# Attention groups of two 256-edge pairs in place of four 128-edge tiles

**Profile.** The page is one execution under the profiler, slowest core; times in us unless marked ns, Lnnn a source line. Parts: engine busy times, 40 slices in busy tenths (PEclk is TensorE's granted clock), DMA queues, the critical chain, the costliest instruction groups (busy, mean ns, idle before and its releaser), DMA issues. The chain is left out here.

```text
span 11406.4 us, 153685 instructions
## 1 busy us (share of the span) xinstructions
PE 5903.8 (52%) x31516; PEld 5304.3 (47%) x31517; DVE 8095.7 (71%) x27541; ACT 2710.3 (24%) x8140; POOL 7007.9 (61%) x6962
## 2 busy tenths in 40 slices
PE   4444444444777777787754444444444444444441
PEld 4334433444777777777754333333334433333331
DVE  3766677666888888889876666666665666666666
ACT  0122222222555555555530111111110000000000
POOL 2777777775555555555530377777772377777772
PEclk7566665666888888888875555555555555555555
DMA  5666766664222222222230122222223122222223
GB/s 112 188 198 204 207 196 201 198 193 137 74 75 74 74 74 74 75 74 75 74 68 11 31 52 53 53 53 53 53 53 29 35 53 53 53 53 53 53 52 40
DMA packets 822248, 1006.99 MB, mean 88 GB/s; under 512 B 383064, under 2 KB 649908, under 8 KB 822135
## 3 DMA queue, kind: packets, MB, share of 16 engines
q0 software_dynamic: 276992, 682.58, 23.6%
q1 hardware_dynamic: 545143, 323.03, 9.9%
HBM read 754.65 MB, written 250.49 MB: 88 GB/s over the span
## 5 line engine op out<-in xcount | busy, mean ns | idle before, releaser
L1392 POOL DMA_INDIRECT c_g<-ltab,c_rec x3520 | 3346.8, 951 | 1983.5 <-issue 975.4
L1425 PE MATMUL c_psA<-c_g,c_hot 128*128 128x128 f32 x7040 | 1822.5, 441 | 2675.8 <-DVE c_hot L1470 2675.8
L1425 PEld LDWEIGHTS c_psA<-c_g,c_hot 128*128 128x128 f32 x7040 | 1567.7, 328 | 2930.6 <-DVE acc L1467 2863.7
L909 POOL DMA_INDIRECT a_g<-kvtab,a_row x1760 | 1728.5, 982 | 1423.1 <-ACT a_row L917 925.7
L512 POOL DMA_INDIRECT acc<-kvtab,ks x1664 | 1926.5, 1158 | 558.5 <-issue 504.1
L1445 DVE SCALAR_TENSOR_TENSOR c_junk<-iota,c_rec,regA 128x128 f32<-128x128 f32 x3520 | 1030.9, 349 | 1045.7 <-DMA c_g<-ltab,c_rec 1045.4
L576 PE MATMUL e_psE<-e_we,e_eaT 96*128 96x128 f32 x3328 | 740.2, 401 | 1316.1 <-ACT e_eaT L520 1303.2
L1467 DVE TENSOR_TENSOR acc<-acc,c_psA 128x128 f32 x3520 | 991.2, 282 | 544.2 <-issue 500.8
L576 PEld LDWEIGHTS e_psE<-e_we,e_eaT 96*128 96x128 f32 x3328 | 657.8, 298 | 1412.7 <-ACT e_eaT L520 1406.1
L1470 DVE TENSOR_SCALAR c_hot<-iota,c_rec,c_gate 128x128 f32<-128x128 f32 x3520 | 1220.5, 348 | 0.0
L1400 ACT COPY c_rec<-records 128x8 f32 (+1 forms) x880 | 173.0, 197 | 3979.1 <-DVE c_hot L1470 3967.5
(11 more groups left out here) (211 smaller groups left out, 9054.6 us busy)
## 6 DMA issues: line engine op xcount, KB each, us to landing
kvtab<-acc SPq DMA_DIRECT2D x208, 1024.0 KB, 5.4
c_g<-ltab,c_rec POOLq DMA_INDIRECT x3520, 2.5
e_rec<-in_edge_attr SPq DMA_DIRECT2D x103, 512.0 KB, 7.6
a_g<-kvtab,a_row POOLq DMA_INDIRECT x1760
acc<-kvtab,ks POOLq DMA_INDIRECT x1664
ltab<-s_trow SPq DMA_DIRECT2D x28, 451.5 KB
kvtab<-n_kv SPq DMA_DIRECT2D x14, 899.5 KB, 4.8
out<-x_res SPq DMA_DIRECT2D x1, 6208.0 KB
```

The source lines that it names most:

```text
L909: nc.gpsimd.indirect_dma_start(out=g[r][:, j, :], out_offset=None, in_=kvtab2, in_offset=bass.IndirectOffsetOnAxis(row[r][:, j:j + 1].bitc ...
L1392: nc.gpsimd.indirect_dma_start(out=g[r][:, j, :], out_offset=None, in_=ltab, in_offset=bass.IndirectOffsetOnAxis(rec[r][:, j, 0:1].bitcast ...
L1425: m = nc.tensor.matmul(psA[r][:, j * D:(j + 1) * D], hot[r % 2][:, j, :], g[r][:, j, 0:D], start=True, stop=True)
```

**Old kernel.**

| what | before |
|---|---|
| time, median of 3 (range) | 11406.74 us (11405.0 to 11413.23) |
| profiled execution: its time, its span | 11408.3 us, 11406.4 us |
| busy PE / DVE / ACT / POOL | 5903.8 / 8095.7 / 2710.3 / 7007.9 us |
| granted TensorE clock, mean | 0.635 |
| DVE adds into the accumulator (L1087) | 3520, 831.2 us busy, 280 ns each |
| DVE maximum over the turned scores (L1041) | 440, 533.3 us busy, 1212 ns each |
| GpSimd gathers of the attention (L909) | 1760, 1728.5 us busy, 982 ns each |
| convolution gathers (L1392), both layers | 3520, 3346.8 us busy, 951 ns each |

**Reference program.**

```python
q = (x @ Wq + bq)[dst].reshape(-1, HEADS, CH)
k = (x @ Wk + bk)[src].reshape(-1, HEADS, CH)
v = (x @ Wv + bv)[src].reshape(-1, HEADS, CH)
e = (edge_attr @ We).reshape(-1, HEADS, CH)      # edge_attr: 32 cosines of times, 64 messages
alpha = jnp.sum(q * (k + e), axis=-1) / math.sqrt(CH)
m = jax.ops.segment_max(alpha, dst, num_segments=N)
ex = jnp.exp(alpha - m[dst])
denom = jax.ops.segment_sum(ex, dst, num_segments=N)
a = ex / (denom[dst] + 1e-16)
out = jax.ops.segment_sum(((v + e) * a[:, :, None]).reshape(-1, HEADS * CH), dst, num_segments=N)
```

**Patch.** In the destination order every bucket is filled up to a multiple of 256 edges (a pair of tiles) instead of 128, so both tiles of a pair belong to one bucket. A group still holds four tiles of 128 edges, now as two pairs. Each pair has one entry in the bucket table, one maximum over 256 scores and head, one step of the running maximum, and one sum in PSUM to which both tiles' matmuls add, so that VectorE makes four additions into the accumulator for a group. The exponents stand one after each of the last three additions, and the reading of the bucket numbers stands ahead of the maximum. The bound on the number of tiles rises from 1,760 to 1,856, and so the groups from 440 to 464. The source order of the convolutions keeps its 1,760 tiles. The order's buffers, tables and decoding follow in size.

```diff
--- before.py
+++ after.py
...
+PAIR = 2 * P
+MAX_PAIRS = -(-((E + NB * (PAIR - 1)) // PAIR) // 8) * 8
+D_TILES = 2 * MAX_PAIRS
+D_QUADS = MAX_PAIRS // 2
+PTBL = MAX_PAIRS + 8
...
         def fill(k):
             us.then(nc.vector.tensor_copy(bins[:, 0, :], psS[:, 1024 + k * 512:1024 + k * 512 + NB]))
-            us.then(nc.vector.tensor_scalar(bins[:, 1, :], bins[:, 0, :], float(P - 1), None, ALU.add))
+            unit_size = (PAIR, P)[k]
+            us.then(nc.vector.tensor_scalar(bins[:, 1, :], bins[:, 0, :], float(unit_size - 1), None, ALU.add))
             us.then(nc.vector.tensor_copy(bins_i[:], bins[:, 1, :]))
-            us.then(nc.vector.tensor_scalar(bins_i[:], bins_i[:], 7, None, ALU.logical_shift_right))
+            us.then(nc.vector.tensor_scalar(bins_i[:], bins_i[:], (8, 7)[k], None, ALU.logical_shift_right))
             us.then(nc.vector.tensor_copy(bins[:, 1, :], bins_i[:]))
             us.then(nc.vector.memset(bins[:, 3, :], 0.0))
             us.then(nc.vector.tensor_tensor_scan(bins[:, 2, :], bins[:, 1, :], bins[:, 3, :], 0.0, ALU.add, ALU.add))
-            us.then(nc.vector.scalar_tensor_tensor(bins[:, 0, :], bins[:, 1, :], float(P), bins[:, 0, :], ALU.mult, ALU.subtract))
-            us.then(nc.vector.tensor_scalar(bins[:, 1, :], bins[:, 0, :], c["icol"][:, 0:1], None, ALU.is_gt))
+            us.then(nc.vector.scalar_tensor_tensor(bins[:, 0, :], bins[:, 1, :], float(unit_size), bins[:, 0, :], ALU.mult, ALU.subtract))
             us.then(nc.vector.tensor_scalar(bins[:, 3, :], c["iota"][:, 0:NB], float(P), float(-NONE), ALU.mult, ALU.add))
-            us.then(nc.vector.tensor_tensor(bins[:, 3, :], bins[:, 3, :], bins[:, 1, :], ALU.mult))
-            return nc.vector.tensor_scalar(keys[k][:, PAD0:PAD0 + NB], bins[:, 3, :], float(NONE), None, ALU.add)
+            for h in range(unit_size // P):
+                if h:
+                    us.then(nc.vector.tensor_scalar(bins[:, 0, :], bins[:, 0, :], float(-P), None, ALU.add))
+                us.then(nc.vector.tensor_scalar(bins[:, 1, :], bins[:, 0, :], c["icol"][:, 0:1], None, ALU.is_gt))
+                us.then(nc.vector.tensor_tensor(bins[:, 1, :], bins[:, 3, :], bins[:, 1, :], ALU.mult))
+                m = nc.vector.tensor_scalar(keys[k][:, PAD0 + h * NB:PAD0 + (h + 1) * NB], bins[:, 1, :], float(NONE), None, ALU.add)
+            return m
...
-    tmax = sb("tmax", [P, 4, HEADS])
-    mx = [sb(f"mx{k}", [P, 5, HEADS]) for k in range(2)]
-    old = sb("old", [P, 4, HEADS])
-    penq = [sb(f"penq{k}", [P, 4]) for k in range(4)]
-    dd = [sb(f"dd{k}", [P, 2, 4, HEADS]) for k in range(2)]
-    ex = [sb(f"ex{k}", [P, 2, 4, HEADS]) for k in range(2)]
+    tmax = sb("tmax", [P, 2, HEADS])
+    mx = [sb(f"mx{k}", [P, 3, HEADS]) for k in range(2)]
+    old = sb("old", [P, 2, HEADS])
+    penq = [sb(f"penq{k}", [P, 2]) for k in range(4)]
+    dd = [sb(f"dd{k}", [P, 6, HEADS]) for k in range(2)]
+    ex = [sb(f"ex{k}", [P, 6, HEADS]) for k in range(2)]
...
     def sums(i):
-        at = 512 * (i // 2) + (i % 2) * HEADS * HW
-        return psA[:, at:at + HEADS * HW]
-
-    TOTAL = QUADS + 2
+        return psA[:, 512 * i:512 * i + HEADS * HW]
+
+    TOTAL = D_QUADS + 2
...
             pe.wait_ge(hotT_ready, q + 1)
             wait_used(pe, qk_ready, q)
-            _, bs = nc.values_load_multi_w_load_instructions(brow[0:1, bass.ds(4 * q, 4)], engines=[mybir.EngineType.PE],
+            _, bs = nc.values_load_multi_w_load_instructions(brow[0:1, bass.ds(2 * q, 2)], engines=[mybir.EngineType.PE],
                                                              min_val=0, max_val=NB - 1, skip_runtime_bounds_check_because="the table is clamped to the last bucket")
             for j in range(4):
-                m = nc.tensor.matmul(psQ[:, j * D:(j + 1) * D], hotT[r][:, j * P:(j + 1) * P], q_all[:, bass.ds(bs[j], 1), :].rearrange("p o d -> p (o d)"),
+                m = nc.tensor.matmul(psQ[:, j * D:(j + 1) * D], hotT[r][:, j * P:(j + 1) * P], q_all[:, bass.ds(bs[j // 2], 1), :].rearrange("p o d -> p (o d)"),
                                      start=True, stop=True)
             m.then_inc(qg_ready, 1)
 
...
             if live(q - 1):
                 wait_used(pe, mx_ready, q)
                 for j in range(4):
-                    m = nc.tensor.matmul(psM[:, 2 * j:2 * j + 2], hotT[p][:, j * P:(j + 1) * P], mx[p % 2][:, j + 1, :], start=True, stop=True)
+                    m = nc.tensor.matmul(psM[:, 2 * j:2 * j + 2], hotT[p][:, j * P:(j + 1) * P], mx[p % 2][:, j // 2 + 1, :], start=True, stop=True)
                 m.then_inc(m_ready, 1)
             if live(q + 1):
                 query(q + 1, (r + 1) % 4)
...
                 wait_used(pe, tmax_ready, q)
                 for j in range(4):
                     for h in range(HEADS):
-                        m = nc.tensor.transpose(psX[:, (2 * j + h) * P:(2 * j + h + 1) * P], sc[:, j, h, :], c["ident"][:])
+                        m = nc.tensor.transpose(psX[:, ((j // 2 * 2 + h) * 2 + j % 2) * P:((j // 2 * 2 + h) * 2 + j % 2 + 1) * P], sc[:, j, h, :], c["ident"][:])
                 m.then_inc(sc_turned, 1)
             if live(q + 2):
                 turn_hot(q + 2, (r + 2) % 4)
             if live(q - 1):
                 wait_used(pe, wv_ready, q)
                 for j in range(4):
-                    m = nc.tensor.matmul(sums(j), hot[p][:, j, :], wv[p % 2][:, j, :, :].rearrange("p h w -> p (h w)"), start=True, stop=True)
+                    m = nc.tensor.matmul(sums(j // 2), hot[p][:, j, :], wv[p % 2][:, j, :, :].rearrange("p h w -> p (h w)"),
+                                         start=j % 2 == 0, stop=j % 2 == 1)
                 m.then_inc(sum_ready, 1)
 
         pe.wait_ge(table_in, 32)
...
 
         def penalties(q, r):
 
-            nc.vector.tensor_copy(penq[r][:], pen[:, bass.ds(4 * q, 4)]).then_inc(mx_step, 1)
-            nc.vector.tensor_copy(mx[r % 2][:, 0, :], mx[(r + 1) % 2][:, 4, :]).then_inc(mx_step, 1)
+            nc.vector.tensor_copy(penq[r][:], pen[:, bass.ds(2 * q, 2)]).then_inc(mx_step, 1)
+            nc.vector.tensor_copy(mx[r % 2][:, 0, :], mx[(r + 1) % 2][:, 2, :]).then_inc(mx_step, 1)
 
         def maxima(q, r):
 
...
             m_ = mx[r % 2]
             dve.wait_ge(mx_step, 6 * q + 2)
             dve.wait_ge(sc_turned, q + 1)
-            nc.vector.tensor_reduce(tmax[:].rearrange("p t h -> p (t h)"), psX[:].rearrange("p (t d) -> p t d", d=P), AX.X, ALU.max).then_inc(tmax_ready, 1)
+            nc.vector.tensor_reduce(tmax[:].rearrange("p t h -> p (t h)"), psX[:].rearrange("p (t d) -> p t d", d=PAIR), AX.X, ALU.max).then_inc(tmax_ready, 1)
             dve.wait_ge(tmax_ready, q + 1)
             for h in range(HEADS):
-                m = nc.vector.tensor_tensor_scan(m_[:, 1:5, h], penq[r][:], tmax[:, :, h], m_[:, 0, h:h + 1], ALU.add, ALU.max)
+                m = nc.vector.tensor_tensor_scan(m_[:, 1:3, h], penq[r][:], tmax[:, :, h], m_[:, 0, h:h + 1], ALU.add, ALU.max)
             m.then_inc(mx_ready, 1)
 
         def exponents(q, r, step):
...
             m_, d = mx[r % 2], dd[r % 2]
             if step == 0:
                 dve.wait_ge(mx_ready, q + 1)
-                nc.vector.tensor_tensor(old[:], m_[:, 0:4, :], penq[r][:].unsqueeze(2).broadcast_to([P, 4, HEADS]), ALU.add).then_inc(mx_step, 1)
+                nc.vector.tensor_tensor(old[:], m_[:, 0:2, :], penq[r][:].unsqueeze(2).broadcast_to([P, 2, HEADS]), ALU.add).then_inc(mx_step, 1)
             elif step == 1:
                 dve.wait_ge(m_ready, q + 1)
-                nc.vector.tensor_tensor(d[:, 0, :, :].rearrange("p t h -> p (t h)"), score[r % 2][:].rearrange("p t h -> p (t h)"),
+                nc.vector.tensor_tensor(d[:, 0:4, :].rearrange("p t h -> p (t h)"), score[r % 2][:].rearrange("p t h -> p (t h)"),
                                         psM[:, 0:8], ALU.subtract).then_inc(mx_step, 1)
             elif step == 2:
                 dve.wait_ge(mx_step, 6 * q + 3)
-                nc.vector.tensor_tensor(d[:, 1, :, :], old[:], m_[:, 1:5, :], ALU.subtract).then_inc(mx_step, 1)
+                nc.vector.tensor_tensor(d[:, 4:6, :], old[:], m_[:, 1:3, :], ALU.subtract).then_inc(mx_step, 1)
             elif step == 3:
 
                 dve.wait_ge(mx_step, 6 * q + 4)
-                nc.vector.tensor_scalar(d[:, 0, :, :], d[:, 0, :, :], 0.0, None, ALU.min).then_inc(mx_step, 1)
+                nc.vector.tensor_scalar(d[:, 0:4, :], d[:, 0:4, :], 0.0, None, ALU.min).then_inc(mx_step, 1)
             else:
                 dve.wait_ge(mx_step, 6 * q + 6)
                 dve.sem_inc(dd_ready, 1)
 
         def weigh(q, r):
             dve.wait_ge(ex_ready, q + 1)
-            e = ex[r % 2][:, 0, :, :]
+            e = ex[r % 2][:, 0:4, :]
             nc.vector.tensor_tensor(wv[r % 2][:, :, :, 0:CH], g[r][:, :, D:KE].rearrange("p t (h d) -> p t h d", h=HEADS),
                                     e.unsqueeze(3).broadcast_to([P, 4, HEADS, CH]), ALU.mult)
```

(77 more changed lines are left out.)

11 lines of the change are left out of this document (3 added, 8 removed).

**After the run.** Slower: a run takes 0.54% more time than it did.

The changed kernel took 11467.66 us (11461.64 to 11472.17, median of 5) against 11405.0 us (11400.79 to 11413.23): 1.0054 times the time before, 95% interval 1.0043 to 1.0065, or 63 us slower. The forecast was 11320 us.

The account below looks back on a forecast made before the run. VectorE was taken to bound the attention at 7.04 us a group; less 0.63 plus 0.08 for clock gives 6.49. 464 x 6.49 = 3011 us against 3098, a gain of 87 us: 11320 us, range 11200 to 11410.

Parts of the forecast that it names:

- The extra groups: Attention loop: 24 more groups, 464 against 440, were counted as taking 156 us of the gain.
- The bucket numbers: VectorE behind the scans: 0.33 us of issue ahead of the first addition should go, as the numbers are read earlier.
- The exposed product: Subtraction after the scans: with fewer additions hiding TensorE's product, some 0.5 us of new wait; a group loses about 0.63 us.
- The fourth addition: VectorE around the subtraction: no cost booked; remaining stages keep their work, apart from table and decoding steps too small to count.
- TensorE's clock: TensorE in the attention: half its 1.25 us slack goes, so it sets the pace at lower clock, 0.08 us a group.
- The undisturbed turn: One attention group before the clock allowance: 7.04 us less about 0.63 us, so 6.41 us.
- The way to the other side: Attention: TensorE follows no faster than 6.75 us a group, time about 11440 us; slower by over 0.2% given chance 0.07.

Follow-up runs that it names:

- the one with four numbers at any 8 bytes: Changed kernel, but VectorE and TensorE read four bucket numbers per register load at multiples of 8 bytes and use the first two: 11466.8 us, 1.0055 times the kernel before.

**Why the prediction was wrong.**

The change made the kernel 0.54% slower, 11467.7 us against 11405.0, because its 24 extra groups cost 161 us and the cheaper turns gave back only 98 us. A turn, the time from one group's running maximum to the next, fell from 7.05 to 6.83 us: 0.22 us each over 440. With the attention cut to 440 groups and nothing else altered the changed kernel took 11300.0 us; 24 turns of 6.83 us are 164 us, so the nearly empty groups cost as much as the others. The forecast had 0.55 us a turn, and with it 11320 us, 87 us faster. At 464 groups a turn had to come under 440 x 7.05 / 464 = 6.69 us to win anything.

In a turn VectorE reduces the scores of one group and takes the maximum over the turned scores of another. Two scans bring the running maximum up to date, and TensorE multiplies it with the one-hot matrices ("the product"). VectorE meanwhile makes its additions into the accumulator, and then subtracts the product from the scores; the next one-hot matrices follow. The mean steps from 3000 to 5600 us make up the 0.22 us: first scan to subtraction 0.60 us shorter (2.31 to 1.71), to the one-hot matrices 0.13 longer, to the score reduction 0.03 longer, to the maximum 0.20 longer (0.60 to 0.80), to the next scan 0.01 longer.

Point by point:

- **The extra groups** were put at 156 us and measured at 161. Right.
- **The bucket numbers.** This is the step that failed. The forecast booked 0.33 us of issue time behind the scans as gone, since the register load of the bucket numbers moves ahead of the maximum, and booked nothing at the new place. There the load holds up the maximum by 0.20 us a turn. In the old place it would have been almost free now, because VectorE waits there for the product. With the load alone put back behind the maximum the changed kernel took 11348.6 us and a turn 6.61 us, 0.46% faster than the kernel before and inside the forecast's range. The early place is not bad in itself: the kernel before, given the same early reading, gained 96 us (11302.6 us). Its load of four numbers takes 0.344 us, and the maximum is held up by 0.02 us; the changed kernel's load of two takes 0.529 us. With loads of four numbers in the early place, on VectorE and TensorE, the changed kernel took 11394.2 us and a turn 6.65 us, so the form of the load alone cost 0.18 us of a turn. No row of the prediction priced it.
- **The exposed product.** The forecast said that the additions had hidden the product, that some 0.5 us of new wait would appear, and that a group would lose the 0.63 us by which the way from the scans to the subtraction shortens. The wait is 0.57 us a group (84.3 us for 147). With that wait taken away (the subtraction used VectorE's own maximum) the turn fell by 0.47 us and the kernel took 11255.5 us. So the mechanism was right. The size was partly luck: the 0.60 us measured is a mean over both clocks, and at full clock the way shortened by 0.77 us (2.28 to 1.51). The forecast's own terms do not agree either: 0.94 and 0.33 us saved less 0.5 us of wait are 0.77 us, and the sum used 0.63.
- **The fourth addition.** Before, an addition overlapped the subtraction, and its register work for the address was done ahead. Now that work starts only when the waiting subtraction does, and the addition 0.20 us after it (0.07 before); the one-hot matrices follow 0.13 us later than before. The forecast put this at nothing. Moved ahead of the subtraction, the addition gave turns at full clock 0.25 us, but the mean only 0.03 (11455.7 us).
- **TensorE's clock.** The forecast allowed 0.08 us a group for low clock. The mean turn of 6.83 us lies 0.17 us above the turns at full clock (6.65 us), since a turn at half clock takes 7.35 us: the product takes 1.87 us in place of 1.05, and the subtraction starts 0.80 us later.
- **The undisturbed turn** of 6.41 us looks right beside the 6.39 us measured at full clock with the short load, but two errors cancel in it: the way to the subtraction shortened there by 0.78 us and not 0.63, and the steps behind it took 0.13 us more, of which the forecast had none. From 6.39 us, 0.26 for the dearer load and 0.17 for the half clock lead to the measured turn, where the forecast had 6.41 and 0.08.
- **The way to the other side** that the forecast named, TensorE unable to follow below 6.75 us a turn and 11440 us, came near in time but not in mechanism: with the load put back the same TensorE work ran in turns of 6.61 us.

What stays open is the clock. The share of time at half clock was 0.25 in the changed kernel, and 0.36, 0.34 and 0.33 with the addition moved, the load put back and the load shortened; each of these paid back part of its gain this way. But it fell from 0.31 to 0.19 when the kernel before had its load moved ahead, so shorter turns don't always raise it. Three different kernels (the changed one, the one with four numbers at any 8 bytes, and the kernel before with its load moved ahead) had the same mean turn, 6.826 to 6.828 us, which no run explains. None held the clock fixed, so its price is read from the turns and not shown by an experiment.

**What to carry to other kernels.**

Where an in-order queue waits for another engine, work put ahead of that wait is nearly free and work moved elsewhere may not be; book a moved instruction at its new place as well as at its old one. Here 0.53 us of load cost 0.05 us in the wait and 0.20 us ahead of the maximum. Register loads and address arithmetic are absent from busy time, so look them up by their source line, in the form (count and address) that the change gives them. When a change adds trips to a loop, work out the break-even trip first: here 6.69 us of 7.05. And try the small edit that a large one carries along by itself: moving one load ahead in the kernel before gained 96 us, more than the whole change was forecast to.

**What the hardware showed that was not expected.**

- A register load from SBUF took 0.344 us for four 4-byte numbers at a multiple of 16 bytes from the table's start, 0.529 us for two, and 0.970 us for four at a multiple of 8 bytes only; on TensorE's queue 0.333 us for four and 0.538 us for two. The step from two to four outside the quick case is (0.970 - 0.529) / 2 = 0.22 us a number, an estimate from these two. The Trainium skill, page "Runtime: NRT & Kernel Launch", section "Instruction fetch mechanics", gives about 200 ns a register for such loads, "even for bulk", and other sections of that page speak of them as loads from HBM. The 0.22 us here is for SBUF and agrees in size, but the quick form of four does not follow that rule. Its page "DMA: Bandwidth & Descriptors", section "Latency and other measured facts", gives a floor of about 600 ns for such a load; the loads here were under it, and the measurement decides.
- A register load that ends before the running instruction can still hold up the next one. The loads of 0.344 and 0.529 us ended 0.41 and 0.60 us into a reduction of 0.68 us, and the maximum behind it started 0.20 us after each load's end, 0.62 and 0.80 us into it, against 0.60 us with no load there.
- Shorter turns did not by themselves run at a better clock. With the fourth addition moved ahead of the subtraction, TensorE was busy 2021 of 2500 us in place of 1945 and was granted 0.82 in place of 0.87, nearly the same work spread over more half-clock time, and the kernel gained 12 us where its full-clock turns promised over 100.
